# A recurrent layer's products in three rounded passes, its gates and quantisation rearranged over the engines

## The diff under test

Stage A's left, gate and right products, but for the right branch of the first batch and the output projection, are split: each operand becomes a rounded part (`_hi`, in float32r, copied by ScalarE) and a remainder (`_lo`, subtracted by VectorE or GpSimd), and a product is hi*hi + lo*hi + hi*lo, three times as many matmuls of another kind. The decay is computed as a tanh and an exponential on ScalarE in place of a reciprocal on VectorE; the last tap of the convolution goes from VectorE to ScalarE, the product with the left branch from VectorE to GpSimd. The square roots stand in front of the input gates in every batch. The passes over ctx go to stage B, on VectorE and GpSimd; the split of stage B's weights goes to the end of stage A. Buffers share places, and the rows are normalised in place.

```diff
         def _(act):
+            def last_taps(row):
+                for m in range(KH):
+                    act.wait_ge(r_ready, row * KH + (m + 1))
+                    if row:
+                        act.wait_ge(scanned, (row - 1) * KH + (m + 1))
+                    nc.scalar.activation(u[:, m, :], rin[:, m, 3:], ACT.Identity, bias=col(vec, "conv_b", m),
+                                         scale=col(vec, "w3", m)).then_inc(tap_ready, 1)
+            def high_u(b, m):
+                act.wait_ge(conv_done, b * KH + m + 1)
+                nc.scalar.copy(u_hi[:, m, :], u[:, m, :]).then_inc(u_hi_ready, 1)
...
+            for b in range(1, B - 1):
+                last_taps(b)
+                left_and_high_u(b)
+                high_x(b + 1)
+                decays(b)
+                roots(b)
+                input_gates(b)
+                right(b + 1)
...
         def _(pe):
-            def product(tile, w, m, moving, chunks):
+            def product(out, w_hi, w_lo, m, x_hi, x_lo, chunks):
+                now = slice(m * P, (m + 1) * P)
                 for k in range(chunks):
-                    last = nc.tensor.matmul(ps[:, tile % 8, :], w[:, k, m * P:(m + 1) * P], moving[:, k, :],
-                                            start=(k == 0), stop=(k == chunks - 1))
-                last.then_inc(tile_done, 1)
+                    nc.tensor.matmul(out, w_hi[:, k, now], x_hi[:, k, :], start=(k == 0), stop=False)
+                for k in range(chunks):
+                    nc.tensor.matmul(out, w_lo[:, k, now], x_hi[:, k, :], start=False, stop=False)
+                for k in range(chunks):
+                    last = nc.tensor.matmul(out, w_hi[:, k, now], x_lo[:, k, :], start=False, stop=(k == chunks - 1))
+                return last
...
             def gates(b):
-                pe.wait_ge(conv_done, b * KH + KH)
...
+                    if m == 0:
+                        pe.wait_ge(u_lo_ready, b * KH + KH)
...
         def _(pool):
+            def low_u(b):
+                for m in range(KH):
+                    pool.wait_ge(u_hi_ready, b * KH + m + 1)
+                    nc.gpsimd.tensor_tensor(u_lo[:, m, :], u[:, m, :], u_hi[:, m, :].bitcast(F32), ALU.subtract).then_inc(u_lo_ready, 1)
+            def times_left(b):
+                for m in range(KH):
+                    pool.wait_ge(scanned, b * KH + m + 1)
+                    nc.gpsimd.tensor_tensor(z_of[b][:, m, :], z_of[b][:, m, :], left[:, m, :], ALU.mult).then_inc(z_ready, 1)
+            pool.wait_ge(wa_hi_ready, 1)
+            nc.gpsimd.tensor_tensor(flat(wa_lo), flat(wa), flat(wa_hi).bitcast(F32), ALU.subtract).then_inc(wa_lo_ready, 1)
+            low_u(0)
+            pool.wait_ge(wi_hi_ready, 1)
+            nc.gpsimd.tensor_tensor(flat(wi_lo), flat(wi[:]), flat(wi_hi).bitcast(F32), ALU.subtract).then_inc(wi_lo_ready, 1)
...
         def _(dve):
+            def variances(b):
+                for m in range(KH):
+                    dve.wait_ge(a_ready, b * KH + (m + 1))
+                    steps.after(nc.vector.tensor_scalar(inverse[:], beta[:, m, :], 0.5, 0.5, ALU.mult, ALU.add))
+                    steps.after(nc.vector.tensor_tensor(beta[:, m, :], a[:, m, :], inverse[:], ALU.mult))
+                    steps.after(nc.vector.tensor_scalar(a[:, m, :], beta[:, m, :], -2.0, 1.0, ALU.mult, ALU.add))
+                    last = nc.vector.scalar_tensor_tensor(out=beta[:, m, :], in0=beta[:, m, :], scalar=0.25e-12, in1=inverse[:],
+                                                          op0=ALU.max, op1=ALU.mult)
+                    last.then_inc(var_ready, 1)
...
 # stage B: two halves of the shift by GpSimd, the other passes by VectorE, a part in each tile n
+            def shift_c(b, half):
+                now = slice(half * KD * D // 2, (half + 1) * KD * D // 2)
+                pool.wait_ge(c_rounded, b + 1)
+                nc.gpsimd.tensor_tensor(c[:, b, now], c[:, b, now], big[b % 2][:, now], ALU.add).then_inc(c_shifted, 1)
+            def unshift_c(b, half):
...
+            for n in range(TILES_B, FIRST_QUANT + 3 * B + 3):
+                quantise_c(n)
...
+                b, part = part_of_c(n)
+                if n < B:
+                    see_c(n)
+                elif n >= FIRST_QUANT and b < B:
+                    round_c(b, part)
```

More of the change, by code:

```diff
@@ L109, in sb, with sb_at, sb_twice @@
             return ctx.enter_context(nc.sbuf_tensor("A_" + name, shape, dt))
+        def sb_at(offset, name, shape, dt=F32):
+            return nc.alloc_sbuf_tensor_at("A_" + name, shape, dt, offset=offset).ap()
+        def sb_twice(name, shape, other, other_shape, dt=F32, other_dt=F32):
+            offset = next_place(nc)
+            return sb(name, shape, dt), sb_at(offset, other, other_shape, other_dt)
         def sem(name):
             return stage_semaphore(nc, ctx, "A_" + name)
-        wl, wr = sb("wl", [P, KD, HID]), sb("wr", [P, KD, HID])
@@ L117, in rglru_layer @@
+        u_hi = sb("u_hi", [P, KH, S], F32R)
+        xrow = sb("xrow", [P, KD, D])
+        u, left, a, gate_i, beta = (sb(n, [P, KH, S]) for n in ("u", "left", "a", "gate_i", "beta"))
+        inverse, zeros = sb("inverse", [P, S]), sb("zeros", [P, D])
+        bo = sb("bo", [P, D])
         vec = sb("vec", [P, len(VECTORS) * KH])
         half_b = sb("half_b", [P, KH])
-        z, s, s2, p, rate = (sb(n, [P, KH]) for n in ("z", "s", "s2", "p", "rate"))
-        bo = sb("bo", [P, D])
-        xT = sb("xT", [P, KD, S])
@@ L308, in _ @@
                                         myself[:, c:c + 1], None).then_inc(scattered, 16)
[L309 to L314, removed]
+            inverse_deviations(0)
+            times_left(1)
+            add_bias(1)
+            low_u(2)
+            inverse_deviations(1)
+            times_left(2)
+            add_bias(2)
+            low_u(3)
+            add_bias(3)
+            times_left(3)
+            pool.wait_ge(w_b_hi_ready, 1)
+            nc.gpsimd.tensor_tensor(flat(w_b_lo[:, 0]), flat(w_b[:, 0]), flat(w_b_hi[:, 0]).bitcast(F32), ALU.subtract).then_inc(w_b_lo_ready, 1)
+            inverse_deviations(2)
+            pool.wait_ge(w_b_hi_ready, 2)
+            nc.gpsimd.tensor_tensor(flat(w_b_lo[:, 1]), flat(w_b[:, 1]), flat(w_b_hi[:, 1]).bitcast(F32), ALU.subtract).then_inc(w_b_lo_ready, 1)
+            inverse_deviations(3)
+            pool.wait_ge(w_b_lo_ready, 2)
         @block.scalar
@@ L322, in _, with first_high_x, high_x @@
             nc.scalar.activation(z[:], z[:], ACT.Exp, scale=-1.0).then_inc(ready, 1)
-            act.wait_ge(ready, 2)
+            def first_high_x():
+                for k in range(KD):
+                    act.wait_ge(front_in[k], 32)
+                    nc.scalar.copy(x_hi[:, k, :], xT[:, k, :]).then_inc(x_hi_ready, 1)
+            def high_x(b):
+                act.wait_ge(x_in, b * 16)
+                nc.scalar.copy(x_hi, xT[:]).then_inc(x_hi_ready, 1)
             def right(row):
@@ L347, in one_pass, with input_gates, roots @@
                                          bias=col(vec, "ba", m)).then_inc(act_took, 1)
+                if b == 0:
+                    act.wait_ge(ready, 2)
+                for m in range(KH):
                     act.wait_ge(act_took, A_took(b, m))
+                    nc.scalar.activation(beta[:, m, :], a[:, m, :], ACT.Exp, scale=minus_twice_rate[:, m:m + 1])
                     nc.scalar.activation(a[:, m, :], a[:, m, :], ACT.Tanh, scale=rate[:, m:m + 1]).then_inc(a_ready, 1)
[L350 to L357, removed]
+            def input_gates(b):
+                for m in range(KH):
+                    act.wait_ge(tile_done, I_done(b, m))
+                    nc.scalar.activation(z_of[b][:, m, :], ps[:, (I_at(b) + m) % 8, :], ACT.Tanh, scale=0.5,
+                                         bias=half_b[:, m:m + 1]).then_inc(act_took, 1)
+            def roots(b):
                 for m in range(KH):
@@ L360, in one_pass, with left_and_high_u @@
                     nc.scalar.activation(beta[:, m, :], beta[:, m, :], ACT.Sqrt).then_inc(beta_ready, 1)
[L361 to L364, removed]
-            right(0)
-            for b in range(B - 1):
-                one_pass(b, True)
-            one_pass(B - 1, False)
+            def left_and_high_u(b):
+                if b:
+                    act.wait_ge(z_ready, b * KH)
+                left_gate(b, 0)
+                left_gate(b, 1)
+                high_u(b, 0)
+                left_gate(b, 2)
+                high_u(b, 1)
+                left_gate(b, 3)
+                high_u(b, 2)
+                left_gate(b, 4)
+                high_u(b, 3)
+                high_u(b, 4)
@@ new lines, in _ @@
+            first_high_x()
+            act.wait_ge(wl_in, 16)
+            nc.scalar.copy(flat(wl_hi), flat(wl[:])).then_inc(wl_hi_ready, 1)
+            act.wait_ge(wa_in, 16)
+            nc.scalar.copy(flat(wa_hi), flat(wa)).then_inc(wa_hi_ready, 1)
+            right(0)
+            last_taps(0)
```

(185 more changed lines are left out.)

215 lines of the change are left out of this document (88 added, 127 removed).

## The program it belongs to

```python
# stage A, B=4 batches of S=512 tokens, D=512, HID=640
left = gelu(x @ Wl + bl)
u = causal_conv(x @ Wr + br, conv_w, 4 taps) + conv_b
r, i = sigmoid(u @ Wa + ba), sigmoid(u @ Wi + bi)
log_a = -8 * softplus(-lam) * r
a, beta = exp(log_a), sqrt(maximum(1 - exp(2 * log_a), 1e-12))
h[t] = a[t] * h[t-1] + beta[t] * (i * u)[t]
x = layernorm(x + (left * h) @ Wo + bo)
# stage B: e is the expert of the token's id
x = layernorm(x + (silu(x @ ctx[e].T) * (x @ ctx[e].T)) @ ctx[e].T)
# prepared for the fifth layer
scale = 448 / max(amax(abs(ctx)), 1e-12);  q = float8_e4m3fn(clip(ctx * scale, -448, 448))
```

## Where the time went without the edit

| | |
|---|---|
| three runs | 2489.88, 2477.8, 2478.26 us |
| the profiled execution's own time | 2491.43 us |
| its span in the trace | 2489.7 us |
| busy in the span: TensorE, VectorE, ScalarE, GpSimd | 2235.5, 1401.6, 675.4, 698.7 us |
| TensorE matmuls of stage A | first at 4.57 us, the last group ends at 385.30 us |
| TensorE products of stage B | first at 403.85 us, last group ends at 532.60 us |
| VectorE reciprocals of stage A | 20 of 128x512, 3353 ns each |
| VectorE passes over ctx (128x2048) | 8 at 2292 ns, 4 reductions at 2280 ns, 16 at 1227 to 1285 ns |

### Profiler output for the unedited kernel

One profiled execution on the slowest core, in us unless ns is written; L12 is line 12 of the kernel. 1 busy time (PEld: TensorE's weight loads), 2 busy tenths in 40 slices (PEclk: granted clock), 3 DMA queues, 4 the chain that ended last, 5 costly groups with the idle time before them and its releaser, 6 DMA issues. The chain is left out here.

```text
span 2489.7 us, 29975 instructions
## 1 busy us (share of the span) xinstructions
PE 2235.5 (90%) x10235; PEld 1064.2 (43%) x10238; DVE 1401.6 (56%) x3204; ACT 675.4 (27%) x1186; POOL 698.7 (28%) x1018
## 2 busy tenths in 40 slices
PE   9999997979999999889999988478888888799993
PEld 4444444865444443444444443233333333344441
DVE  6999885647412224456676664945657564422224
ACT  2222222321011221233434332523232222002223
POOL 2210002325523321233333433011213131125553
PEclk9999998989999999999999997689999999999997
DMA  7332102244048775164333330310000000064554
GB/s 277 135 102 93 50 10 71 77 153 160 10 150 258 245 232 178 70 137 95 78 84 73 89 65 1 109 71 1 2 18 1 18 27 18 17 199 84 88 88 150
DMA packets 101700, 235.45 MB, mean 95 GB/s; under 512 B 18918, under 2 KB 42646, under 8 KB 94398
## 3 DMA queue, kind: packets, MB, share of 16 engines
q1 hardware_dynamic: 79006, 191.83, 24.4%
q0 software_dynamic: 22560, 41.87, 7.9%
HBM read 174.69 MB, written 63.53 MB: 96 GB/s over the span
## 5 line engine op out<-in xcount | busy, mean ns | idle before, releaser
L1913 DVE CUSTOM_DVE_ANT_0 D_ps<-D_ps,D_mask 128x256 f32<-128x256 f32 (+1 forms) x512 | 186.8, 420 | 68.6 <-PE D_ps L1810 67.6
L1662 POOL TENSOR_SCALAR_AFFINE_SELECT D_probs<-D_probs 128x256 f32<-128x256 f32 x256 | 106.6, 422 | 287.5 <-ACT D_probs L1720 287.3
L1720 ACT ACTIVATE D_probs<-D_ps 128x512 f32<-128x512 f32 (+1 forms) x256 | 125.4, 543 | 165.2 <-PE D_ps L1832 165.0
L2913 DVE TENSOR_REDUCE F_neg_max<-F_ps 128x4 f32<-128x2048 f32 (+1 forms) x64 | 93.9, 1489 | 109.4 <-PE F_ps L2811 103.2
L3355 PE MATMUL G_ps<-G_gate_up,G_xgT 128*128 x304 | 137.0, 593 | 0.3 <-DVE G_xgT L3446 0.3
L2663 ACT ACTIVATE F_probs<-F_ps 128x1536 f32<-128x1536 f32 (+1 forms) x48 | 76.4, 1592 | 187.2 <-PE F_ps L2827 187.2
L1223 PE MATMUL C_ps<-C_down_shared,C_hs 128*128 128x512 f32 x256 | 115.4, 600 | 2.3 <-DVE C_hs L1390 2.3
L1211 PE MATMUL C_ps<-C_xT,C_gate_shared 128*128 128x512 f32 x256 | 115.4, 593 | 0.5 <-ACT C_xT L1086 0.5
L1211 PE MATMUL C_ps<-C_xT,C_up_shared 128*128 128x512 f32 x256 | 115.1, 592 | 0.0
L1810 PE MATMUL D_ps<-D_k_stack,D_q_stack 96*128 96x256 bf16 (+1 forms) x512 | 92.6, 266 | 8.8 <-DVE D_maxima L1913 7.2
L1060 POOL DMA_INDIRECT expert_sums<-C_y,C_of_slot x32 | 50.3, 1571 | 173.7 <-ACT C_y L1127 116.8
(11 more groups left out here) (508 smaller groups left out, 4607.9 us busy)
## 6 DMA issues: line engine op xcount, KB each, us to landing
C_ring<-moe_experts_dram SPq DMA_DIRECT2D x32, 1536.0 KB, 7.0
qk_parts<-D_parts SPq DMA_DIRECT2D x32, 384.0 KB, 2.6
B_w<-ctx_dram SPq DMA_DIRECT2D x8, 1024.0 KB, 5.7
expert_sums<-A_cq SPq DMA_DIRECT2D x1, 8192.0 KB, 29.9
C_ring<-expert_sums SPq DMA_DIRECT2D x5, 1536.0 KB, 10.1
D_q_stack<-qk_parts SPq DMA_DIRECT2D x16, 384.0 KB, 4.8
D_k_stack<-qk_parts SPq DMA_DIRECT2D x16, 384.0 KB, 7.7
B_w<-ctxT_dram SPq DMA_DIRECT2D x1, 4096.0 KB, 15.4
```

The source lines that it names most:

```text
L1662: last = nc.gpsimd.affine_select(now[:, :, 0:P], now[:, :, 0:P], [[0, 2], [1, P]], ALU.is_ge, 0.0, base=0, channel_multiplier=-1)
L1720: nc.scalar.activation(probs[at % 2][:, 2 * pair:2 * pair + 2, 0:w], ps[:, 4 + unit % 3, :].rearrange("p (h q) -> p h q", h=2)[:, :, 0:w], ...
L1913: last = nc.vector.tensor_tensor_reduce(now, now, mask[:, first:256], 1.0, -3e38, ALU.add, ALU.max, maxima[n % 2][:, head, t:t + 1])
L2913: last = nc.vector.tensor_reduce(neg_max[n % 2][:, :, t], ps[:, 0:GROUP, at:at + w], AX_X, ALU.max, negate=True)
```

## Timing with the edit

Change in run time: +1.2%.

The changed kernel took 2515.05 us (median of 10), the kernel before 2484.95 us beside it: ratio 1.0119, 95% interval 1.0102 to 1.0136, so it is 1.2% slower. The profiled execution took 2517.36 us with a span of 2515.6 us, 25.9 us more than the span before.

A forecast was written before the change was run, and what follows sets the result against it. Stage A was taken as bound by TensorE, with VectorE close behind. The terms -55 + 20 - 4 + 8 gave about -31 us, so 2447 us, between 2427 and 2468.

The forecast's parts named there:

- stage A gaining about 55 us: Stage A: 340 of its 440 products become three rounded passes each, about 55 us less.
- giving 20 back: Stage A: first gates about 7 us, last batch about 5, first batch's decay chain 3, GpSimd slowing VectorE 5.
- stage B's start gaining 4: Stage B's start: loses its 5.62 us wait for the weights' remainders, but loads of ctx take some of it.
- 8 us in contention and a longer tail: Stage B: VectorE, at 12.45 of 20 us, and GpSimd take on the passes over ctx, costing 8 us.
- put 5 us on it in stage A: Stage A: GpSimd slows VectorE while both work, 5 us more.
- Three passes cost 0.70 us against about 0.86: Products: three rounded passes, issued every 0.23 us, cost 0.69 us against about 0.86 for a plain product.
- 10 were forecast: Stage A's first batch: gates wait for rounding, convolution and remainders, about 7 us; the decay chain adds 3.
- where it was 5: Stage A's last batch: with no output projection in between, about 5 us come back.
- The square roots ahead of the input gates: Stage A: they delay the gates' eviction, but PSUM has room; TensorE waits a few microseconds only in the first batch.
- well over 100: Stage A: VectorE loses reciprocals, passes over ctx, a tap and a product, well over 100 us.
- The prediction's way to the other side: Gates wait in every batch, 15 us each; stage B becomes VectorE-bound, 20 us; about 2500 us; slower had 0.04.

## Afterwards

### Why the prediction was wrong

The forecast was 2447 us, 31 us faster; measured were 30 us slower. Its likeliest case was a sum of stage A gaining about 55 us and giving 20 back, stage B's start gaining 4, and stage B losing 8. Measured by TensorE's timeline (the ends of stage A's last matmul and of stage B's last product, the starts of stage B's first product and of stage C) stage A came to -24.4 us in place of -35, stage B's start to +7.5 in place of -4, and stage B with the gap behind it to +44.5 in place of +8.

**The main cause** is the work on ctx that moved into stage B. With all of it left out there the kernel took 2462.66 us against 2515.05 us, 52 us less, 46 of them in stage B and the gap behind it. Most of it is GpSimd's 16 additions and subtractions: without them alone it took 2483.52 us, 31.5 us less; among stage B's products TensorE then waited 8.9 us less for VectorE and 2.5 us less for gathered rows, and was busy for 8.3 us less at a higher mean clock (0.96 against 0.92). The reduction over partitions is worth 11.0 us (2504.1 us without it). On TensorE's timeline stage B's products took 165.6 us; GpSimd's passes account for 19.9 of the 38.4 us that leaving out all the work on ctx gives back, the reduction for 11.6, and 6.9 are left for VectorE's own passes, if the parts add up. The gap to the next stage had grown by 7.7 us, and without GpSimd's passes all of that went: in the changed kernel two of them ran right ahead of the last rows' store and one behind it.

**The step that failed** is "8 us in contention and a longer tail" for stage B. The prediction read one row, three convolution steps in 4.99 us beside GpSimd and 2.33 alone, as two engines that slow each other, put 5 us on it in stage A, and in stage B set the new passes against VectorE's slack, as it was busy for 12.45 of 20 us. What happens is a full wait: the pass of 0.54 us took up to 5.80 us, until GpSimd's two instructions were done. Eleven of 19 such passes were held, and together they took 43.1 us in place of 10.3, on an engine whose results TensorE needs in every tile. Slack by busy share says little there. That the waiting costs more than the amount of work is shown by giving GpSimd's passes to VectorE: 18.4 us more on it, and the kernel became 16.8 us faster (2498.27 us). The amount costs as well: those 18.4 us made the kernel 14.8 us slower than without the passes.

The Trainium skill, on the page "SBUF — State Buffer", section "Who interferes with whom", says that VectorE and GpSimd take a shared pair of SBUF ports for a whole instruction and that the other one fully blocks, for VectorE's two-port modes and for its instructions with two SBUF inputs against a GpSimd instruction that reads SBUF. The trace agrees in the lengths: the normalising pass of 5.75 us ended 0.29 us after GpSimd's second, and stage A's products with beta, which have two SBUF inputs, took 1.67 us beside GpSimd's 1.66 in place of 0.69:

```profile
249.82 0.69 DVE L709 TENSOR_TENSOR A_gate_i<-A_gate_i,A_beta 128x512 f32<-128x512 f32 x1
...
251.85 1.66 POOL L323 TENSOR_TENSOR A_gate_i<-A_gate_i,A_left 128x512 f32<-128x512 f32 x1 [33.86 <-DVE A_gate_i L711]
...
252.39 1.67 DVE L709 TENSOR_TENSOR A_gate_i<-A_gate_i,A_beta 128x512 f32<-128x512 f32 x1
```

The port itself is not in a trace, nor is the mode in which the normalising pass ran.

**A term that was missing**: the reduction moved from stage A, where GpSimd had nothing urgent, to stage B, where GpSimd issues every gather. It takes 0.38 us, with 6.30 and 6.95 us of silence around it; with an addition of one column in its place the first silence went, and GpSimd's next pause (4.83 us) was a plain wait for VectorE. The Trainium skill's "GPSIMD Engine Reference", section "Instruction dispatch", gives about 6 us for loading code at the first call of a freshly loaded kernel, without an instruction in the profile; the gap ahead agrees in length, but no run here shows what fills it.

**Right** were the product and most of TensorE's waits. Three passes cost 0.70 us against about 0.86, as forecast, and TensorE's part of stage A ended 24.4 us earlier. Its waits there came to 20.9 us where 20 were given back in the forecast, but elsewhere: 8.7 in the first batch, where 10 were forecast, and 12.21 in the last, where it was 5. Sending GpSimd's bias additions behind the remainders alone brought the last one to 8.75 us, though the kernel's time did not move clear of its spread (2515.64 us). The square roots ahead of the input gates cost TensorE one wait of 1.21 us, in the first batch.

**Stage A and the way out of it** gained 16.9 us together (24.4 less 7.5), where 39 were forecast. The sum had no term for the clock: behind the waits of 3.51, 3.97 and 12.21 us the next 12 or 13 instructions were issued every 0.43 us in place of 0.23, about 2.5 us lost each time and 7.6 in all. VectorE was relieved by 78 us in place of the "well over 100": it was busy for 333.35 us of stage A before and 255.58 after, as the 60 convolution steps grew from 47.8 to 68.4 us and the 20 products with beta from 13.8 to 29.4. Then 7.5 us were lost ahead of stage B, where a gain of 4 was forecast: the normalisation of the third batch, 4 passes of 0.55 us, took 6.09 us beside GpSimd's remainder of the weights, and the last rows came out later behind it; no run isolates that.

The prediction's way to the other side, engines that hold each other up until the gates wait in every batch and stage B is bound by VectorE, had the right mechanism at a chance of 0.04 for slower. Its half in stage B came, at 44.5 us in place of its 20; its half in stage A did not, as the gates waited in the first and the last batch alone.

### What to carry to other kernels

Before elementwise work goes to GpSimd, look at which VectorE instructions on the path will run beside it, and count for each of the kinds that were held here a wait until GpSimd's instruction is done, not a share of slack; if it must be there, keep it out of stages in which VectorE feeds TensorE tile by tile. An engine that issues gathers should not be given a rare instruction that comes with a long gap. A gain in the stage that was rebuilt has to be weighed against the stage that receives the work.

### What was not expected of the hardware

VectorE could wait through two GpSimd instructions in a row: 5.75 us beside 2.39 and 2.36. Such a wait stands in the profile as a longer instruction and as busy time: over stage B's products VectorE looked busy for 135.61 of 165.60 us in the changed kernel, and for 103.71 of 145.70 us without GpSimd's passes, with 171 instructions of its own in both.
